# Attention and feed-forward sandwich: the second product one group behind the first, and the row statistics finished a stage earlier

## The edit

The loop over groups runs five times. In pass `grp` the first product of group `grp` is followed by the second product of group `grp - 1`. The ring of gelu outputs grows from 12 to 16 chunks; the stages stay where they are in the list of passes. The square root, the reciprocal and the product that finish the row statistics go from the start of B1 to the end of A2. Two row buffers less are used: `varrow` shares `e2row`, and `nbrow` shares `tmprow`.

```diff
-    g_ring = at([P, 12, 512], BF16, c); c += width([P, 12, 512], BF16)
+    g_ring = at([P, 16, 512], BF16, c); c += width([P, 16, 512], BF16)
...
-    murow, e2row, arow, tmprow, brow, varrow = [r[0:1, :] for r in rowt]
-    nbrow = brow
+    murow, e2row, arow, tmprow = [r[0:1, :] for r in rowt]
+    varrow = e2row
+    nbrow = tmprow
...
-
-    def c_stageB1(w):
-        wp = w % 2
         s.op("act", lambda e: e.activation(tmprow, varrow, AF.Sqrt,
                                            bias=consts[0:1, 0:1]),
              reads=[rows_B, consts_B], writes=[rows_B])
...
             op0=ALU.mult, op1=ALU.mult),
             reads=[rows_B], writes=[rows_B])
+    def c_stageB1(w):
+        wp = w % 2
...
-        for grp in range(4):
+        for grp in range(5):
             gb = grp % 2
-            for k in range(8):
+            for k in (range(8) if grp < 4 else []):
                 hc = 8 * grp + k
...
-            for k in range(8):
+            for k in (range(8) if grp < 4 else []):
                 hc = 8 * grp + k
                 par = (hc // 4) % 2
-                slot = hc % 12
+                slot = hc % 16
...
-            for t in range(4):
+            fgrp = grp - 1
+            fgb = fgrp % 2
+            for t in (range(4) if fgrp >= 0 else []):
                 for dh in range(2):
                     f2 = 2 + (t * 2 + dh) % 2
                     for k in range(8):
-                        hc = 8 * grp + k
-                        slot = hc % 12
+                        hc = 8 * fgrp + k
+                        slot = hc % 16
...
-                                 sw2t_sb[gb][:, k, 512 * dh:512 * (dh + 1)],
+                                 sw2t_sb[fgb][:, k, 512 * dh:512 * (dh + 1)],
...
-                    if grp == 0:
+                    if fgrp == 0:
...
-                    if grp == 3 and dh == 1:
+                    if fgrp == 3 and dh == 1:
                         c_epi_part1(w, t)
```

More of the change, by code:

```diff
@@ L326, in build_program @@
     outstage = [at([P, D], F32, c + i * 4096) for i in range(2)]; c += 8192
-    rowt = [at([1, 512], F32, c + i * 2048) for i in range(6)]; c += 12288
+    rowt = [at([1, 512], F32, c + i * 2048) for i in range(4)]; c += 8192
     lncolC = [at([P, 16], F32, c + i * 64) for i in range(2)]; c += 128
@@ L764, in build_program @@
     xn2tm_B = B_("xn2tm"); xn2fm_B = [B_("xn2fm0"), B_("xn2fm1")]
-    gring_B = [B_(f"g{i}") for i in range(12)]
+    gring_B = [B_(f"g{i}") for i in range(16)]
     sw1t_B = [B_(f"sw1t{i}") for i in range(3)]
@@ L1057, in build_program @@
                     for k in range(8):
-                        hc = 8 * grp + k
-                        slot = hc % 12
-                        s.op("pe", lambda e, slot=slot, t=t, dh=dh, k=k, gb=gb,
-                             f2=f2: e.matmul(
+                        hc = 8 * fgrp + k
+                        slot = hc % 16
+                        s.op("pe", lambda e, slot=slot, t=t, dh=dh, k=k,
+                             fgb=fgb, f2=f2: e.matmul(
                                  cps[f2], g_ring[:, slot, P * t:P * (t + 1)],
-                                 sw2t_sb[gb][:, k, 512 * dh:512 * (dh + 1)],
+                                 sw2t_sb[fgb][:, k, 512 * dh:512 * (dh + 1)],
                                  start=(k == 0), stop=(k == 7)),
-                             reads=[gring_B[slot], sw2t_B[gb]],
+                             reads=[gring_B[slot], sw2t_B[fgb]],
                              writes=[cps_B[f2]], acc=True)
-                    if grp == 0:
+                    if fgrp == 0:
                         s.op("dve", lambda e, t=t, dh=dh, f2=f2: e.tensor_copy(
```

## The computation

```python
x = x + _layernorm(attn(_layernorm(x)))      # 16 heads of 64, causal, q = k = v
x = x + _layernorm(ffn(_layernorm(x)))
# ffn:
h = einsum('bsd,hd->bsh', x, alpha1 * sign(w1)) + b1   # hidden width 4096
h = gelu(h, approximate=False)
out = einsum('bsh,dh->bsd', h, alpha2 * sign(w2)) + b2
```

## Baseline

| | before |
|---|---|
| two timed runs | 3480.43 and 3536.88 us |
| profiled execution, time | 3483.0 us |
| profiled execution, span of the slowest core | 3481.5 us |
| mean granted TensorE clock, core 7 | 0.821 |
| PE busy | 2729.7 us (78%) |
| ACT busy | 1417.0 us (41%) |
| DVE busy | 1179.6 us (34%) |

### Its profile

One profiled execution on the slowest core, in us unless ns is written; L12 is line 12 of the kernel. 1 busy time (PEld: TensorE's weight loads), 2 busy tenths in 40 slices (PEclk: granted clock), 3 DMA queues, 4 the chain that ended last, 5 costly groups with the idle time before them and its releaser, 6 DMA issues.

```text
span 3481.5 us, 41241 instructions; the slowest of 8 cores (3470.1 to 3481.5 us)
## 1 busy us (share of the span) xinstructions
PE 2729.7 (78%) x10596; PEld 1122.0 (32%) x10596; DVE 1179.6 (34%) x2146; ACT 1417.0 (41%) x1881; POOL 360.0 (10%) x413
## 2 busy tenths in 40 slices
PE   0288888888888888888887487878887887888786
PEld 0033333333333333333332133333333333333332
DVE  8622222222222222221111433545444444434343
ACT  1166665667556755677777011111111111112111
POOL 4310101010111011100000101010101010010100
PEclk9997887778677866788889588888888898888898
DMA  4321111111112110000001434444444354444353
GB/s 128 89 73 52 32 50 54 58 40 51 30 47 70 43 51 22 25 18 11 12 13 37 123 85 110 133 109 136 117 136 107 98 141 114 141 111 143 79 140 91
DMA packets 343394, 271.79 MB, mean 78 GB/s; under 512 B 278401, under 2 KB 278657, under 8 KB 341122
## 3 DMA queue, kind: packets, MB, share of 16 engines
q1 hardware_dynamic: 316162, 184.60, 19.5%
q0 software_dynamic: 27008, 84.57, 8.2%
HBM read 218.39 MB, written 50.59 MB: 77 GB/s over the span
## 4 chain that ended last, share of the span: by engine, by line
PE 63%; DVE 13%; issue 9%; ACT 5%; DMA 4%; POOL 4%; DVEq 0%; ACTq 0%; POOLq 0%; SPq 0%
PE ps_big L711 15%; PE ps_big L1042 13%; PE ps_big L1061 10%; PE ps_b L652 7%; PE ps_a L652 6%; PE ps_tbf L617 4%; ACT ar L719 3%; POOL ar L889 2%; ACT ar L725 2%; DMA ar<-scr_sw2t 2%; PE ps_tbf L938 2%; PE ps_tbf L504 2%; PE ps_a L824 2%; PE ps_tbf L554 2%; DMA ar<-x_in 2%
## 5 line engine op out<-in xcount | busy, mean ns | idle before, releaser
L725 ACT ACTIVATE ar<-ps_big 128x1024 bf16<-128x1024 f32 x896 | 877.7, 1024 | 484.0 <-PE ps_big L711 474.2
L711 PE MATMUL ps_big<-ar,ar 65*128 65x512 bf16 (+3 forms) x2304 | 781.3, 420 | 46.3 <-ACT ar L725 32.2
L1042 PE MATMUL ps_big<-ar,ar 128*128 128x512 bf16 x2048 | 518.2, 419 | 66.2 <-ACT ar L1050 66.0
L1050 ACT ACTIVATE ar<-ps_big,b_sb,alpha_sb 128x512 bf16<-128x512 f32 x256 | 198.7, 780 | 693.5 <-PE ps_big L1042 692.9
L1061 PE MATMUL ps_big<-ar,ar 128*128 128x512 bf16 x2048 | 453.8, 381 | 30.9 <-DVE ar L1072 19.3
L652 PE MATMUL ps_b<-ar,ar 128*65 128x512 bf16 (+3 forms) x1280 | 420.9, 414 | 16.6 <-DVE ar L731 16.3
L652 PE MATMUL ps_a<-ar,ar 128*65 128x512 bf16 (+3 forms) x1024 | 346.0, 425 | 54.3 <-DVE ar L731 54.2
L731 DVE TENSOR_TENSOR ar<-ar,tril 128x128 bf16<-128x128 bf16 x512 | 113.8, 225 | 759.9 <-ACT ar L719 724.1
L711 PEld LDWEIGHTS ps_big<-ar,ar 65*128 65x128 bf16 x2304 | 199.0, 106 | 432.9 <-issue 393.5
L1042 PEld LDWEIGHTS ps_big<-ar,ar 128*128 128x128 bf16 x2048 | 214.9, 106 | 362.3 <-issue 169.6
L1072 DVE TENSOR_TENSOR ar<-ar,ps_big 128x512 f32<-128x512 f32 x192 | 131.5, 685 | 494.5 <-PE ps_big L1061 483.9
(11 more groups left out here) (120 smaller groups left out, 1837.2 us busy)
## 6 DMA issues: line engine op xcount, KB each, us to landing
ar<-scr_sw1t SPq DMA_DIRECT2D x64, 1024.0 KB, 5.7
ar<-scr_sw2t SPq DMA_DIRECT2D x256, 256.0 KB, 3.1
scr_o<-ar POOLq DMA_DIRECT2D x128, 130.0 KB, 2.3
ar<-x_in SPq DMA_DIRECT2D x32, 512.0 KB, 3.8
ar<-w_in SPq DMA_DIRECT2D x32, 512.0 KB, 4.3
ar<-w_in SPq DMA_DIRECT2D x16, 1024.0 KB, 6.4
ar<-scr_o POOLq DMA_DIRECT2D x16, 1024.0 KB, 8.1
ar<-x_in POOLq DMA_DIRECT2D x8, 2048.0 KB, 16.8
```

The lines of the kernel that those rows point to most:

```text
L711: e.matmul(psg[sp2][:, 512 * j + c0:512 * (j + 1)], bufK[hb][0:SLOT, P * kc:P * (kc + 1)], bufQ[hb][0:SLOT, 512 * w + c0:512 * (w + 1)], s ...
L725: er = s.op("act", lambda e, gp=gp, sp2=sp2: e.activation(PT[gp], psg[sp2], AF.Exp), reads=[psg_B[sp2][0], psg_B[sp2][1]], writes=[PT_B[gp]])
L1042: e.matmul(cps[pq], sw1t_sb[par][:, hc % 4, c_, :], xn2_fm[wp][:, c_, :], start=(c_ == 0), stop=(c_ == 7)),
L1050: s.op("act", lambda e, hc=hc, slot=slot, pq=pq: e.activation(g_ring[:, slot, :], cps[pq], AF.Gelu, bias=b1_sb[:, hc:hc + 1], scale=alpha1 ...
```

## On the chip

About level: a run takes 0.28% less time than it did.

| | before | after |
|---|---|---|
| timed median | 3484.41 us (28 runs) | 3474.26 us (30 runs) |
| ratio, 95% interval | | 0.9972 [0.9964, 0.9980] |
| span of the profiled execution, slowest core | 3481.5 us (core 7) | 3476.1 us (core 0) |
| first A1 matmul (the start of the second part) to the end, on that core | 1564.2 us | 1548.4 us |
| the same, mean of the 8 cores | 1561.5 us | 1551.1 us |

The changed kernel is 0.28% faster, about 10 us. The medians include runs in which one die was disturbed; the ratio compares the undisturbed runs alone. In the profiled executions the second part is 15.8 us shorter on the core shown and 10.4 us shorter in the mean of the 8 cores. The first part, which the change does not touch, ended 10.4 us later on the core shown.

The account below looks back on a forecast made before the run. TensorE was taken to set the pace in the feed-forward stage, with gains only in waits between blocks. Three seams, -23, +19 and 0 to +10 us, sum to -4 to +6 us on the profiled 3483 us: 3484 us, within 3450 to 3515 us.

Parts of the forecast that it names:

- the row work that leaves B1: Reciprocal, multiply-add and half a microsecond move into the previous first-product block: -3.3 us in seven windows, -23 us.
- its square root that now stands before the gelus of group 1: Row operations, loads, root and gelu make 6.2 us against 3.5 us covered by two PSUM banks: +19 us.
- the window's end: From last second product to third gelu block: 37.4 us before, 37.2 us or up to 1.8 more after; 0 to +10 us.
- the moved rows: Row statistics moved from B1 to A2: -23 us from B1's seam, +19 us from the root before group 1's gelus.
- that charge: One more table load of 1.28 us, since a gelu now lies between two square roots; taken off the 4.6 us saved.
- The denominator step: At the window's end, behind group 2: 0.7 + 0.3 + 10.3 = 11.3 us after the change.
- The strongest way to slower: Granted clock falls at 14 new or longer waits, about 3.5 us each: near 3530 us; slower by over 2%: 0.04.
- The idea that a delayed second product must help because its gelus are ready earlier: Feed-forward stage: rejected, since second-product blocks already follow without a wait there; the delay by itself wins nothing.

## Looking back

### Why the prediction was right on the time, and where its terms were off

**The time.** The forecast was no change within 2%, 3484 us, in a range of 3450 to 3515 us. Measured were 3474.26 us and a ratio of 0.9972 [0.9964, 0.9980]. The forecast sum of -4 to +6 us fell short of the gain: about -10 us were measured. The prediction had the three places that move and the sign at each (the row work that leaves B1, its square root that now stands before the gelus of group 1, and the window's end), but not the way they balance. It had the moved rows nearly cancel themselves (-23 and +19 us) and the window's end cost 0 to +10 us. With the rows alone the kernel gained 24 us, and the new order alone cost 10 us. So it was in part luck that the forecast came within 10 us: it had the moved rows bring 4 us where they bring 24 us, and an error of that size showed less because the new order cost all of its 0 to +10 us.

**The main cause.** The gain comes from one part: the square root, the reciprocal (3.34 us) and the product of the row statistics left TensorE's path ahead of B1, the stage of the second layer norm, and run beside the first product of group 1. With this part alone, in the old order, the kernel took 3460.05 us against 3483.7 us, ratio 0.9936. The delayed second product works against it: alone it took 3494.04 us, ratio 1.0035.

**The rows' gain was set at -3.3 us per window and measured -5.5 us** (-5.11 us in the wait ahead of B1, -0.41 us in B1). The prediction added up 4.6 us of row work and took one table load of 1.28 us off. The step that failed is that charge. The load happens (2294.07 us in one window of the changed kernel), but ScalarE was idle there, and the root of the last tile has to wait for VectorE's statistics anyway. From the start of the last statistics operation (2294.65 us) to the gelu's load (2296.45 us) it takes 1.80 us, as it did before (2113.07 to 2114.87 us). A load that starts on an idle engine while its last input is still being made cost nothing here. The row work itself was 0.5 us too short: TensorE's wait was 5.04 us before, since the hand-overs between the engines belong to it.

**The root ahead of group 1's gelus was set at +2.7 us and measured +1.8 us in both comparisons with the kernel before.** The wait itself is there: two banks are filled, TensorE stops for 2.1 to 2.2 us, and resumes when the root (0.72 us), a load of 1.28 us and a gelu are done. But the block it lengthens had not taken the ideal 13.8 us before; it took 14.6 to 16.2 us, part of it at the lower clock (mean granted clock 0.94 in a block of 14.67 us, 0.85 in one of 16.20 us). With the order changed and the root left in B1, it took 15.0 us, and 17.3 us with the root: +2.3 us. The 2.7 us were near that wait; what the sum left out is that the block was already slow.

**The window's end was set at 0 to +1.7 us and measured +2.6 us.** The prediction summed up the time to the third block of matmuls of the next window's first product: 37.4 us before and 37.2 to 39.0 us after. The measured 37.5 us (2553.68 to 2591.16 us in a typical window) fits, but by errors that cancel. The denominator step took 10.8 us instead of 11.3 us. VectorE's epilogue ended 23.7 us after the last second product began instead of 21.3 us, because the first 16 matmuls of that product took 5.78 us, at the lower clock, where they took 3.47 us before. From there 3.0 us passed instead of 4.6 us, because the first of the two table loads was again hidden: it ran at 2583.61 us, while ScalarE waited for statistics.

What made the window's end longer came behind the point where the sum stopped. The 48 matmuls that follow took 12.9 to 13.0 us instead of 10.52 us, a mean granted clock of 0.81 between the two levels of 1.2 and 2.4 GHz, because TensorE had just stood idle for 4.4 us behind the epilogue's roots. Before, the idle time and the slow matmuls lay around A1, the division by the denominators, and the clock was back at its upper level when these 48 began. With the epilogue's tail (its square roots, the normalization and the stores) moved behind A2, the stage of sums over features, that wait was gone and the whole block of 64 ran in 13.9 us at clock 1.00. The kernel before had the same wait of 4.44 us and the same slow matmuls, 12.79 us for 48, between its last two windows, where no A1 covers the roots; the price could have been read there. The Trainium skill, in "TensorE: Matmul & The Clock Gate", section "Wait — 56ns, not 53.3ns?", gives 426.7 ns per matmul of 512 columns at 1.2 GHz and 215.7 ns at 2.4 GHz; the trace agrees for the upper level, with 64 matmuls in 13.81 us, 215.8 ns each.

**The strongest way to slower, a fall of the clock at each of 14 waits and 3530 us, was half seen.** The clock fell behind the longer wait at each window's end and cost 2.4 us. Behind the wait for the row root, 48 matmuls ran in 10.52 us, at full speed.

**What a switch of tables costs.** In the changed kernel gelu follows root by one load: 2247.01 us to 2248.31 us, 1.30 us. The Trainium skill, in "ScalarE: Activation LUTs", section "What ACT_TABLE_LOAD costs", gives 2.66 us per switch, of which 1.38 us is a drain. No row here shows such a drain, and the measurement decides.

**The idea that a delayed second product must help because its gelus are ready earlier** was rejected by the prediction, and rightly: 64 second-product matmuls took 13.8 us before and after wherever VectorE was free. The last gelu of a group takes 0.79 us, and the second product needs it only after seven matmuls, 1.5 us.

### What to carry to other kernels

Ask of a software pipeline not only what the delayed stage no longer waits for, but what now stands ahead of it in each engine's queue. Here the epilogue's square roots, once covered by A1, came to stand right before the gelus that TensorE needed. The cheap win was to finish a small serial chain (root, reciprocal, product on one row) one stage before its reader needs it. When two changes come together, run each alone: here one brought 0.64% and the other took 0.35% back.

### What the runs showed of the hardware

- A reciprocal of one row of 512 numbers takes VectorE 3.34 us, and one of 16 rows of 512 takes 3.33 us as well; one of 128 rows of a single number takes 0.16 us. A multiply-add of one row of 512 takes 0.69 us. In these rows the elements of a row cost time, and further rows beside it do not.
- After an idle time of 4.4 us TensorE's next 48 matmuls took 12.9 to 13.0 us instead of 10.52 us. After the shorter wait for the row root of 2.16 us they took 10.52 us. The idle time alone does not give the price: behind the 8.0 us at B1 the next 48 took 12.5 us.
- In the changed kernel VectorE waited 0.86 and 0.53 us for the stores of the output tiles. With the epilogue's tail behind A2, about 30 us later in the window, it waited 3.63 and 3.35 us. Two output buffers that nearly sufficed at one place did not at the other.
